# A graph layer and a mixture of eight experts: half of the nodes' first layer made during the edges, and the routing logits taken from the second layer

## What was changed

- During the edges, each loop over four superblocks also takes one tile of 128 nodes: it loads h, turns it, multiplies it by h's half of U1 and by gate_w, and keeps the result (`zh`, 264 wide). All 49 tiles are made in this way.
- The sums of a superblock go through one PSUM bank in place of two; VectorE's add of a finished sum moves from the end of its step to a place behind the one-hot.
- In the nodes, layer 1 multiplies only `aggr`, and VectorE adds `zh`. Layer 2 has eight more columns, U2 @ gate_w, so the logits come with it. ScalarE makes x + h from h, mean and spread, and also the normalised rows; c2 comes in by a matmul with ones.
- The table of the lists, the zero rows behind them, and the loading and splitting of the first expert's weights move from the experts' start into the nodes. The experts' bias parts are made before the first rows are taken.
- Masks move to the first stage; buffers are shared between stages.

```diff
 edges, VectorE
             def step(k, u, start, filled, nth, ahead=True):
+                if start >= 4:
+                    word = entry(dve, table, k - 4, 0)
                 if ahead:
                     split_x(k + 1, (u + 1) % 4)
                 if start >= 2:
                     onehot(k - 2, (u - 2) % 4, start < 4)
+                if start >= 4:
+                    add(k - 4, u, start < 5, word)
                 if u % 2 == 1:
                     lo(k, u, start < 2, nth)
                 if start >= 2:
                     low_msg(k - 2, (u - 2) % 4, start < 6)
-                if start >= 4:
-                    word = entry(dve, table, k - 4, 0)
                 if start >= 1:
                     message(k - 1, (u - 1) % 4, filled)
-                if start >= 4:
-                    add(k - 4, u, start < 5, word)
 edges, TensorE
                 if not first:
-                    pe.wait_ge(sum_added, k - 1)
+                    pe.wait_ge(sum_added, k)
                 segment(k, u, oh[u % 2]).then_inc(sum_done, 1)
...
+            def turn_nodes(i, first):
+                pe.wait_ge(ha_in, i * 16 + 16)
+                if not first:
+                    pe.wait_ge(zh_kept, i)
+                for c in range(DC):
+                    last = nc.tensor.transpose(pturn[:, c * P:(c + 1) * P], ha[:, c * P:(c + 1) * P], kept.ident[:])
+                last.then_inc(ha_turned, 1)
+
+            def make_zh(i, first):
+                pe.wait_ge(hta_done, i + 1)
+                if first:
+                    pe.wait_ge(u1_scaled, 1)
+                for m in range(DC):
+                    for c in range(DC):
+                        mm(pzh[:, m * P:(m + 1) * P], kept.u1[:, c, m * P:(m + 1) * P], hta[:, c, :],
+                           start=c == 0, stop=c == DC - 1)
+                for c in range(DC):
+                    last = mm(pzh[:, D:ZW], hta[:, c, :], kept.gw[:, c, :], start=c == 0, stop=c == DC - 1)
+                last.then_inc(zh_done, 1)
...
+                if u == 1:
+                    turn_nodes(i, start < 4)
+                if u == 3:
+                    make_zh(i, start < 4)
 edges, ScalarE
+            def keep_turned(i, first):
+                act.wait_ge(ha_turned, i + 1)
...
+                nc.scalar.activation(hta[:].rearrange("p c n -> p (c n)"), pturn, ACT.Copy).then_inc(hta_done, 1)
+            def keep_zh(i):
+                act.wait_ge(zh_done, i + 1)
+                nc.scalar.activation(kept.zh[:, bass.ds(i, 1), :].rearrange("p o n -> p (o n)"), pzh, ACT.Copy)\
+                    .then_inc(zh_kept, 1)
+            def step(k, u, start, loaded, i):
+                if u == 0 and start >= 4:
+                    keep_zh(i - 1)
+                if u == 2:
+                    keep_turned(i, start < 4)
...
 nodes, ScalarE
+            def base(g):
...
+                for t in range(GT):
+                    n = g * GT + t
+                    last = nc.scalar.activation(x1[g % 2][:, t, 0:D], hg[:, t, :], ACT.Identity,
+                                                bias=kept.mv[:, n, 0:1], scale=sc[:, n:n + 1])
 nodes, TensorE
+            def layer2(g, tiles):
...
+                    mm(to, kept.ones[:], c2parts[:], start=True, stop=False)
                     for c in range(DC):
+                        last = mm(to, s2[g % 2][:, c, t * P:(t + 1) * P], u2x[:, c, :], start=False, stop=c == DC - 1)
+            for g in range(NG):
+                if g + 1 < NG:
+                    layer1(g + 1, 0)
+                layer2(g, range(0, 4))
+                if g + 1 < NG:
+                    layer1(g + 1, 1)
+                if g >= 1:
+                    places(g - 1)
+                layer2(g, range(4, GT))
+            places(NG - 1)
 nodes, VectorE
+            for g in range(NG):
+                if g + 1 < NG:
+                    add_zh(g + 1, 0)
+                update(g, range(0, 4))
+                if g + 1 < NG:
+                    add_zh(g + 1, 1)
+                update(g, range(4, GT))
+                norm(g)
+                logits(g)
+                if g >= 1:
+                    route(g - 1, link)
+                router(g)
+                link = behind_rows(g)
+                if g + 2 < NG:
+                    put_hq(g + 2)
+            split_first()
+            route(NG - 1, link)
+            lists_table()
 nodes, queue of SyncE
+            for e in range(NE):
...
+                sp.dma_start(there, zeros[:]).then_inc(tails_out, 16)
```

More of the change, by code:

```diff
@@ L231, in entry, with edges @@
                           min_val=0, max_val=most)
-def edges(nc, node, aggr, rbf, src_cols, dst_cols, scaled_h, seg_table, w1, b1, w2, b2):
+def edges(nc, kept, first, rbf, src_cols, dst_cols, scaled_h, seg_table, w1, b1, w2, b2, u1, gate_w):
+    aggr = kept.aggr
     with ExitStack() as ctx:
@@ L254, in edges @@
         xr = [a.sb(f"x{i}", [P, 2 * SUP]) for i in range(2)]
[L255 to L258, removed]
+        xs = [first.w2hi[:].rearrange("p c n -> p (c n)")[:, i * SUP:(i + 1) * SUP] for i in range(2)]
+        hid = [first.w1f[:],
+               first.w2f[:].rearrange("p c n -> p (c n)").rearrange("p (c n) -> p c n", c=DC)]
+        hhi, hlo = first.w1hi[:], first.w1lo[:]
         mhi = [a.sb(f"mhi{i}", [P, ST * D], F16) for i in range(4)]
@@ L265, in edges @@
         p2 = [a.ps(f"p2_{i}", [P, ST, D]) for i in range(2)]
-        pg = [a.ps(f"pg{i}", [P, DC, 256]) for i in range(2)]
-        consts_in = a.sem("consts_in")
+        pg = a.ps("pg", [P, DC, 256])
+        pnode = a.ps("pnode", [P, 512])
+        pturn, pzh = pnode[:, 0:D], pnode[:, 0:ZW]
+        ha = a.sb("ha", [P, D])
+        hta = a.sb("hta", [P, DC, P])
+        dshift = a.sb("dshift", [P, ST])
+        consts_in = a.sem("consts_in")
+        node_consts_in = a.sem("node_consts_in")
+        ha_in = a.sem("ha_in")
+        ha_turned = a.sem("ha_turned")
+        hta_done = a.sem("hta_done")
+        zh_done = a.sem("zh_done")
+        zh_kept = a.sem("zh_kept")
+        u1_scaled = a.sem("u1_scaled")
+        extra_shift = a.sem("extra_shift")
         src_in = a.sem("src_in")
@@ L611, in nodes @@
+def nodes(nc, kept, first_expert, scaled_h, lists, out, c1, u2, u2t, c2, c2c, gate_b, ew1, ew2):
     with ExitStack() as ctx:
         a = Alloc(nc, ctx, "node")
[L613 to L616, removed]
+        aggr, zh, gw, u1 = kept.aggr, kept.zh, kept.gw, kept.u1
+        u2x = a.sb("u2x", [P, DC, ZW])
+        u2tf = a.sb("u2t", [P, DC, D])
         c1c = a.sb("c1", [P, DC])
-        c2r = a.sb("c2", [P, D])
@@ L619, in nodes @@
-        gb = a.sb("gate_b", [P, NE])
[L620 to L628, removed]
+        c2col = a.sb("c2col", [P, DC])
@@ new lines, in nodes @@
+        c2b = a.sb("c2b", [P, DC, P])
+        onesf = a.sb("onesf", [P, P])
+        c2f = a.sb("c2f", [P, D])
+        c2parts = a.sb("c2parts", [P, ZW], BF16)
+        gb = a.sb("gate_b", [P, NE])
+        cg = a.sb("cg", [P, 2, NE])
+        hq = a.sb("hq", [P, NT, NE])
+        muq = a.sb("muq", [P, NT, NE])
+        sc = a.sb("sc", [P, NT])
+        hg = a.sb("h", [P, GT, D])
+        s2 = [a.sb(f"s{i}", [P, DC, GN]) for i in range(2)]
+        x1 = [a.sb(f"x1_{i}", [P, GT, ZW]) for i in range(2)]
@@ L637, in nodes @@
         half = a.sb("half", [P, GT])
-        rstd = a.sb("rstd", [P, GT])
+        rstd = [a.sb(f"rstd{i}", [P, GT]) for i in range(2)]
+        shift = [a.sb(f"shift{i}", [P, GT]) for i in range(2)]
+        mg = a.sb("mg", [P, GT, NE])
         logit = a.sb("logit", [P, GT, NE])
@@ new lines, in _ @@
+            sp.dma_start(first_expert.w2f[:], ew2[0:H, :].rearrange("(c p) n -> p c n", p=P)).then_inc(w_in, 16)
+            for g in range(NG):
+                if g + 1 < NG:
+                    sp.wait_ge(base_done, g + 1)
+                    sp.dma_start(hg[:], rows(scaled_h, g + 1)).then_inc(h_in, 16)
+                sp.wait_ge(x1_done, GT * (g + 1))
+                sp.dma_start(rows(out, g), x1[g % 2][:, :, 0:D]).then_inc(x1_sent[g % 2], 16)
+            sp.wait_ge(zero_done, 3)
+            sp.wait_ge(table_done, 1)
@@ L748, in scatter @@
                             in_=f[u][:, t, :], in_offset=None).then_inc(f_sent[u], 16)
-            for g in range(NG):
-                scatter(g, g % 2)
             pool.wait_ge(f_sent[0], 16 * 2 * GT * ((NG + 1) // 2))
             pool.wait_ge(f_sent[1], 16 * 2 * GT * (NG // 2))
-        def turns(k):
-            if isinstance(k, int) and k == 0:
-                return (2, 3), None
-            if isinstance(k, int) and k >= NG - 1:
-                return None, (4 * (NG - 1) + 2 * (k - NG + 1), 4 * (NG - 1) + 2 * (k - NG + 1) + 1)
-            return (k * 4, k * 4 + 3), (k * 4 + 1, k * 4 + 2)
@@ new lines, in silu, with normed @@
+            def silu(g, m):
+                act.wait_ge(zsum_done, g * DC + m + 1)
+                if g >= 2:
+                    act.wait_ge(u2_done, GT * (g - 1))
```

(163 more changed lines are left out.)

570 lines of the change are left out of this document (266 added, 304 removed).

## What the kernel has to compute

```python
h = layernorm(x)
gate = sigmoid(silu(rbf @ W1 + b1) @ W2 + b2)              # per edge, 64 -> 256 -> 256
aggr = segment_sum(gate * h[src], dst)                     # per node
upd = silu(concatenate([h, aggr], -1) @ U1 + c1) @ U2 + c2
x = x + h + upd
f = layernorm(x)
probs = softmax(f @ gate_w + gate_b)                       # 8 experts, the best two are kept
x = x + sum over the two chosen e of probs[e] * (gelu(f @ EW1[e] + eb1[e]) @ EW2[e] + eb2[e])
```

## The kernel as it stood

| quantity | before |
|---|---|
| time, median of three runs | 2195.71 us (2188.26 to 2203.33) |
| the profiled execution's own time | 2190.71 us |
| its span in the trace | 2189.0 us |
| TensorE busy | 1690.3 us (77%) |
| VectorE busy | 1302.2 us (59%) |
| GpSimd busy | 1169.2 us (53%) |
| ScalarE busy | 1055.8 us (48%) |
| mean granted TensorE clock | 0.923 of full speed |

### Its profile

The page is one execution under the profiler, slowest core; times in us unless marked ns, Lnnn a source line. Parts: engine busy times, 40 slices in busy tenths (PEclk is TensorE's granted clock), DMA queues, the critical chain, the costliest instruction groups (busy, mean ns, idle before and its releaser), DMA issues. The chain is left out here.

```text
span 2189.0 us, 35906 instructions
## 1 busy us (share of the span) xinstructions
PE 1690.3 (77%) x11528; PEld 1362.7 (62%) x11529; DVE 1302.2 (59%) x2331; ACT 1055.8 (48%) x1413; POOL 1169.2 (53%) x1023
## 2 busy tenths in 40 slices
PE   0577888788878788877888878759877139999896
PEld 0466666666666666665666666646645128888796
DVE  8456666566656566665665656644565347666665
ACT  4356656566656556665565656632222013433332
POOL 3556666566666566566665656610534505555444
PEclk9989999899999899999999999979988569999998
DMA  7644444444444444344444444442432235565554
GB/s 226 161 103 110 116 116 116 112 115 115 110 115 115 110 111 111 102 115 113 114 119 108 117 109 115 109 128 68 143 111 76 92 100 120 86 120 99 105 110 67
DMA packets 136025, 246.71 MB, mean 113 GB/s; under 512 B 21636, under 2 KB 92679, under 8 KB 135978
## 3 DMA queue, kind: packets, MB, share of 16 engines
q0 software_dynamic: 59136, 131.08, 24.7%
q1 hardware_dynamic: 63912, 100.26, 16.9%
q10 hardware_dynamic: 12932, 14.85, 2.1%
HBM read 200.74 MB, written 45.36 MB: 112 GB/s over the span
## 5 line engine op out<-in xcount | busy, mean ns | idle before, releaser
L332 POOL DMA_INDIRECT edge_ghs<-scaled_h,edge_src x784 | 847.0, 1080 | 524.7 <-DVE edge_p L437 315.0
L437 DVE SCALAR_TENSOR_TENSOR edge_p<-edge_p,edge_ghs 128x1024 f32<-128x1024 f32 x196 | 240.8, 1228 | 320.6 <-ACT edge_p L358 226.9
L556 PE MATMUL edge_p<-edge_w2f,edge_hid 128*128 128x256 f32 x1568 | 375.1, 385 | 31.8 <-issue 30.6
L358 ACT ACTIVATE edge_p<-edge_p 128x1024 f32<-128x1024 f32 x196 | 198.3, 1011 | 355.5 <-remote 258.7
L556 PEld LDWEIGHTS edge_p<-edge_w2f,edge_hid 128*128 128x128 f32 x1568 | 299.6, 193 | 104.3 <-issue 57.4
L346 ACT ACTIVATE edge_hid<-edge_p,edge_b1c 128x512 f32<-128x512 f32 x392 | 247.4, 684 | 178.6 <-remote 157.7
L1185 POOL DMA_INDIRECT out<-exp_y,exp_index x116 | 194.1, 1674 | 225.1 <-DVE exp_y L1292 191.2
L444 DVE TENSOR_TENSOR edge_mlo<-edge_p,edge_mhi 128x1024 f16<-128x1024 f32 x196 | 239.1, 1220 | 44.5 <-ACT edge_mhi L364 42.8
L535 PE MATMUL edge_p<-edge_xs,edge_w1hi 128*128 128x512 f32 x392 | 177.2, 452 | 109.8 <-DVE edge_xs L424 81.4
L558 PE MATMUL edge_p<-edge_w2hi,edge_hhi 128*128 128x256 f32 x784 | 254.8, 325 | 6.8 <-issue 6.8
L560 PE MATMUL edge_p<-edge_w2hi,edge_hlo 128*128 128x256 f32 x784 | 233.7, 298 | 6.5 <-issue 6.4
(11 more groups left out here) (197 smaller groups left out, 3291.7 us busy)
## 6 DMA issues: line engine op xcount, KB each, us to landing
edge_x<-in_rbf SPq DMA_DIRECT2D x196, 256.0 KB
exp_rows<-lists SPq DMA_DIRECT2D x30, 520.0 KB
edge_ghs<-scaled_h,edge_src POOLq DMA_INDIRECT x784
norm_x<-in_x SPq DMA_DIRECT2D x7, 896.0 KB, 11.1
scaled_h<-norm_h ACTq DMA_DIRECT2D x7, 896.0 KB, 4.1
node_x<-in_x SPq DMA_DIRECT2D x7, 896.0 KB
node_h<-scaled_h SPq DMA_DIRECT2D x7, 896.0 KB
out<-node_x SPq DMA_DIRECT2D x7, 896.0 KB, 4.1
```

Source lines behind the costliest of these rows:

```text
L332: nc.gpsimd.indirect_dma_start(out=ghs[u][:, t, :], out_offset=None, in_=scaled_h, in_offset=bass.IndirectOffsetOnAxis(ap=src[:, column:co ...
L358: nc.scalar.activation(p2[u][:], p2[u][:], ACT.Tanh, scale=0.5).then_inc(tanh_done, 1)
L437: nc.vector.scalar_tensor_tensor(out=p2[u % 2][:], in0=p2[u % 2][:], scalar=1.0, in1=ghs[u][:], op0=ALU.add, op1=ALU.mult).then_inc(msg_do ...
L556: last = mm(out, hid[u % 2][:, c, edge], w2f[:, c, :], start=False, stop=end)
```

## Measured

Change in run time: +0.48%.

| quantity | before | after |
|---|---|---|
| time, median of 34 runs each | 2195.37 us (2174.64 to 2221.01) | 2202.41 us (2192.16 to 2222.3) |
| ratio after to before, 95% interval | | 1.0048 (1.0028 to 1.0068) |
| span of the profiled execution | 2189.0 us | 2210.4 us |
| edges: VectorE's first message to its last | 90.0 to 1443.5: 1353.5 us | 88.9 to 1530.4: 1441.5 us |
| nodes: last message to the last scatter | to 1749.9: 306.4 us | to 1778.0: 247.6 us |

The kernel is half a per cent slower. By the two traces the edges lose 88.0 us, the nodes win 58.8 us, the experts' start wins 12.8 us, the rest of the experts loses 6.1 us and the start wins 1.1 us, which makes the 21.4 us between the two spans. (Single executions differ by more than the medians do: the stages are read from one execution each.)

The account below looks back on a forecast made before the run. The prediction took TensorE to set the pace in the nodes and the edges' waits to absorb most added work. From 2196 us, -50 (nodes), -13 (experts' start) and +20 (edges) gave about 2150 us, range 2085 to 2215.

Parts of the forecast that it names:

- Nodes, -50 us: Nodes: dropping h's half of layer 1, turns and separate logits cuts groups from about 33 to 25 to 27 us.
- Experts' start, -13 us: Experts' start: about 18 us of the 28.6 us chain goes; zero writes at the nodes' end give back some 5 us.
- Edges, +20 us: Edges: added matmuls and turns mostly fit into waits, adding 0.4 us a loop, 20 us in 49 loops.
- The step that failed: Edges: TensorE's idle 112 of 600 us, about 5 us a loop, takes in most of the added work.
- The strongest rival: Edges: new work and single bank lengthen a three-engine latency loop in full, 3 us each, +147 us; slower by over 1%: 0.20.

## Review

### Why the prediction was wrong

The prediction was 2150 us; the kernel took 2202.41 us, a ratio of 1.0048 (1.0028 to 1.0068). That lies inside the stated range of 2085 to 2215 us, but the gain that was forecast did not come. Two of its three terms held in size, but not for all of their reasons.

- **Nodes, -50 us: right in size.** The profiled nodes took 58.8 us less. In the groups, which the forecast was about, it is 40.0 us; the other 18.8 us come from a shorter entry, which the forecast did not name: TensorE had waited 16.09 us for the load of h there, and now starts with `aggr` at once. With all node work taken out of the edges, and the edges put back to two banks and the old order, the edges took 1353.8 us against 1353.5 us before and the kernel a ratio of 0.969: nodes and experts together gave 3.1%, about 68 us, against 63 us forecast. TensorE lost the work that filled it, as was argued: from 35.45 of 40 us busy to 27.07.
- **Experts' start, -13 us: right in sum, but by luck.** The stretch from the last scatter to the experts' first matmul fell from 39.6 to 26.8 us. Forecast were 18 us off the chain and 5 us given back by the zero writes at the nodes' end. Off the chain went 12.9 us, with a load of 6.32 us now on it, for which the bias parts wait; and nothing was given back: from the last scatter to the experts' first instruction it is 11 us before and after.
- **Edges, +20 us: wrong, and this sank the forecast.** The step that failed read TensorE's idle time, 112 of 600 us or 5 us a loop, as room into which most of the new matmuls would fit. The edges grew by 88.0 us in the trace. Leaving only the node work out of them, with the single bank and the new order kept, brought the whole to 2083.81 us, a ratio of 0.9499 (0.9444 to 0.9555), and the edges to 1323.9 us: the node work costs 117.6 us, 2.4 us a loop, where 0.4 us was forecast. The work itself was not sized too small (about 3 us a loop forecast, 2.2 us more busy time measured); that the waits would take it in was wrong.

**The main cause: the moved matmuls run in float32, and what that takes of TensorE's time lengthens the edge loop in full and more.** With nothing changed but their operands to bf16, the kernel took 2104.16 us, a ratio of 0.9604 (0.9546 to 0.9662), some 98 us less than the change as it was made. The transposes, loads, copies and handshakes that stayed cost 13.6 us of edges with the bf16 set included.

The idle time was room for little. The bf16 set with its turns is busy 1.03 us a loop and lengthens it by 0.28 us; float32 is busy 1.38 us a loop more and lengthens it by 2.12 us more. TensorE idles in the edges 248 us before, 207 us without the node work, 198 us with it in bf16, 219 us with it in float32. So the bf16 work took some 10 us of idle time away and the float32 work none: of its 117.6 us, 105.8 us are more busy time and the rest more idle time. Part of the idle time before was a wait for the message's low half (78.7 us from 100 to 1300 us), but with bank and order changed it is down to 14.2 us without any node work. The largest part (120.7 us in the same stretch) is idle for which the profile shows no waiting at all, some of it within trains of matmuls, and it is still there, 127.1 us, after the change.

The strongest rival was named with its mechanism: a loop through three engines that the new work lengthens in full, +147 us against -63 us, about 2280 us. Of that the new work came near to its price, 117.6 us of 147. The part that did not come was the single bank's. Its wait shows in the trace, 54.3 us in 1200 us without the node work, yet that run has the shortest edges of all, 1323.9 us against 1353.8 us with two banks and the old order. With two banks in the new order the window's matmuls stood 91.7 us idle for no reason shown, against 26.9 us with one. The 30 us that bank and order win together hid part of the loss in the total. Which of the two wins them is open: the new order with two banks took 2113.3 us, ratio 0.9607 (0.952 to 0.9695), an interval that overlaps both neighbours.

Is it time on TensorE, or the number of instructions? Issuing the bf16 set twice, which gives as many records a loop as float32, took 2125.44 us, a ratio of 0.9648 (0.9553 to 0.9743), so it is not the number alone. Issued five times it holds TensorE for 1.37 us a loop where nothing stalls, against 1.34 us in float32, and the kernel took 2215.1 us, ratio 1.0063 (1.002 to 1.0106), the time of the change: what the loop pays for is time on TensorE, in whatever type and in however many records. Over one bf16 set the five sets cost 1.44 us of loop for each us more that TensorE is busy with them, and float32 1.54 us. What makes a us cost more than a us stays open. Longer idle time (21.6 us of the 104.0 that float32 costs over bf16) and a lower granted clock (0.90 against 0.93) are seen with it, without showing that they are the cause.

In sum: about 68 us won in nodes and experts and some 30 us in the edges by order and bank, against 117.6 us lost to the moved work, 104 of them because it runs in float32. That is some 20 us slower, as the two traces are (21.4 us); the medians are 7 us apart.

### What to carry to other kernels

Idle time of an engine inside a tight loop through several engines is not room until it is known what ends it; gaps for which the profile names no waiting made 113 to 154 us of 1200 us in every run here, with or without the added work. Price moved work at its full time on the engine in the loop that takes it, or more (what float32 took beyond bf16 here cost one and a half times that), and look at its type first: the same products in bf16, turns and copies included, cost 13.6 us in place of 117.6 us, at lower precision for that part. When a change makes one stage faster and another slower, run it once without the moved work, so that the two do not hide each other.

### What the runs showed of the hardware that was not expected

TensorE's clock fell in the middle of the edges, a stage in which the engine is busy 85% of the time, right after a few us in which it mostly stood. In the timeline of the change, TensorE alone (start us, us, what, idle before):

```profile
727.07 0.48 PE L628 MATMUL edge_p<-first_w2hi,edge_w1hi 128*128 128x512 f32 x1
...
733.99 0.19 PE L660 MATMUL edge_pg<-edge_onehot,edge_mhi 128*128 128x64 f16 x1 [1.84 <-issue]
...
735.88 0.19 PE L660 MATMUL edge_pg<-edge_onehot,edge_mhi 128*128 128x64 f16 x1 [1.20 <-issue]
...
737.34 0.21 PE L661 MATMUL edge_pg<-edge_onehot,edge_mlo 128*128 128x64 f16 x1 [1.19 <-issue]
...
737.70 0.78 PE L628 MATMUL edge_p<-first_w2hi,edge_w1hi 128*128 128x512 f32 x1
738.27 0.63 PE L629 MATMUL edge_p<-first_w2hi,edge_w1lo 128*128 128x512 f32 x1
```

Three windows, 710 to 737 us, the last 4 us of it, and 737 to 743 us, with the clock in the third column from the end:

```profile
710.00:737.00 27.00, 21.09 (x165) 16.29 (x163) 13.02 (x19) 12.10 (x17) 16.93 (x16) 1.00 0.49 126
733.00:737.00 4.00, 0.94 (x15) 0.64 (x15) 0.66 (x2) 1.09 (x2) 2.07 (x3) 1.00 0.36 103
737.00:743.00 6.00, 4.61 (x16) 3.38 (x17) 4.64 (x6) 5.94 (x9) 0.93 (x1) 0.50 0.00 1
```

Three stops of 1.84, 1.20 and 1.19 us, two of them in the middle of sixteen short matmuls, leave TensorE busy for 0.94 of the 4 us before the fall from the level of 2.4 GHz to that of 1.2 GHz, and layer 1's matmul then takes 0.78 us where it took 0.48 us a loop step earlier. The Trainium skill, page "TensorE: Matmul & The Clock Gate", section "A second HAM failure mode: psum-queue depth-cycling", describes, for a bf16 kernel, short idles between groups of matmuls that make the clock swing and cost throughput; this trace shows such idles, two of them within a group, and such a fall.

The clock alone does not order the times: the edges took 1353.5 us at a mean of 0.94 before, and 1353.8 us at 0.91 in the run that put them back to that form. And a second buffer that took a wait of 54.3 us away did not shorten the loop: stops without a named cause grew from 26.9 to 91.7 us at the same matmuls.
